# Rows of three GNN tiles in sixteen fetched by one-hot products

## What was changed

Tiles 0, 1 and 2 of group u = 3 of each trip are no longer gathered by GpSimd, which issues 13 gathers a trip and not 16. For each, SyncE loads a window of 384 consecutive table rows (three to a partition). VectorE makes three one-hots for the three tiles together out of the offset of each edge's row within its window, TensorE takes three f32 products of 272 columns per tile into PSUM, and ScalarE copies the result into the row buffer. The fetch of tile 0 stands in group u = 1, those of tiles 1 and 2 in u = 2, one ahead of `sums` and one behind it. The starts and offsets of the windows are computed once, when the sorted list is made, and go through HBM; a number that says that every edge lies within its window joins the guard.

```diff
+BY_PE, SPAN, FETCHED_IN = 3, 3, {1: (0,), 2: (1, 2)}
+WINDOW = SPAN * P
...
+                by_pe = t.keys[at].bitcast(I32)[:, SC - TG * P:SC - (TG - BY_PE) * P]
+                number, offset = (ow[n].rearrange("p (t e) -> p t e", t=BY_PE) for n in ("number", "offset"))
+                step(dve.tensor_scalar(ow["source"].bitcast(I32), by_pe, 8, 0x1FFF, ALU.arith_shift_right, ALU.bitwise_and))
+                step(dve.tensor_copy(ow["number"], ow["source"].bitcast(I32)))
+                step(dve.tensor_scalar(ow["start"], number[:, :, 0], float(NP - WINDOW), None, ALU.min))
+                step(dve.tensor_copy(ow["start_no"].bitcast(I32), ow["start"]))
+                step(dve.tensor_tensor(offset, number, ow["start"].unsqueeze(2).broadcast_to([P, BY_PE, P]), ALU.subtract))
+                step(dve.tensor_scalar(ow["offset_b"].bitcast(BF16), ow["offset"], -float(P), None, ALU.add))
+                step(dve.tensor_scalar(ow["number"], ow["number"], float(N), None, ALU.is_lt))
+                step(dve.scalar_tensor_tensor(ow["offset"], ow["offset"], float(WINDOW - 1), ow["number"], ALU.is_gt, ALU.mult))
+                dve.tensor_reduce(ow["beyond"], ow["offset"], AX.X, ALU.max).then_inc(windows_ready, 1)
...
                 dve.wait_ge(lanes_saved[GNN], 16)
+                dve.wait_ge(offsets_saved, 16)
+                dve.wait_ge(starts_saved, 16)
+                dve.wait_ge(beyond_saved, 16)
...
+    def by_pool(u):
+
+        return range(BY_PE if u == U - 1 else 0, TG)
...
-            for t in range(TG):
+            for t in by_pool(u):
                 eng.indirect_dma_start(out=rows[u][:, t, :], out_offset=None, in_=m.table[g],
...
+            if u == 0 and (not isinstance(i, int) or i):
+                fetch_offsets(i)
+            if u == 2 and (not isinstance(i, int) or i):
+                fetch_windows(i)
+
+        def fetch_offsets(i):
+            if not isinstance(i, int) or i:
+                eng.wait_ge(source_ready, i)
+            eng.dma_start(offsets, m.offsets[bass.ds(i, 1), :].rearrange("o (t e) -> o t e", t=BY_PE).broadcast_to([P, BY_PE, P])
+                          ).then_inc(offsets_in, 16)
+
+        def fetch_windows(i):
+            for t in range(BY_PE):
+                if not isinstance(i, int) or i:
+                    eng.wait_ge(fetched, (i - 1) * BY_PE + t + 1)
+                    alone(eng)
+                start = eng.value_load(m.start_of[0:1, bass.ds(i * BY_PE + t, 1)], min_val=0, max_val=NP - WINDOW)
+                eng.dma_start(windows[t], m.table[g][bass.ds(start, WINDOW), :].rearrange("(p r) w -> p r w", r=SPAN)
+                              ).then_inc(windows_in[t], 16)
...
         def group(i, u, more):
-            k = i * U + u
             if more(U):
-                eng.wait_ge(gathered[u], i * (16 * TG) + 16 * TG)
+                eng.wait_ge(gathered[u], (i + 1) * (16 * len(by_pool(u))))
                 alone(eng)
                 indices(i + 1, u)
+            for t in FETCHED_IN.get(u, ()):
+                move_row(i, t)
+
+        def move_row(i, t):
+            eng.wait_ge(fetched, i * BY_PE + t + 1)
+            if not isinstance(i, int) or i:
+                eng.wait_ge(summed, i * U)
+            eng.copy(rows[U - 1][:, t, :], ps_row).then_inc(moved, 1)
...
+        def source_one_hots(i):
+
+            if not isinstance(i, int) or i:
+                eng.wait_ge(fetched, i * BY_PE)
+            eng.wait_ge(offsets_in, i * 16 + 16)
+            for r in range(SPAN):
+                ins = eng.tensor_scalar(source_one_hot[r], offsets, f["own"][:, r:r + 1], None, ALU.is_equal)
+            ins.then_inc(source_ready, 1)
+
         def products(k, u, arrivals):
 
             o = u % 2
             eng.wait_ge(terms_at_edges, k + 1)
-            eng.wait_ge(gathered[u], arrivals * (16 * TG))
+            if u == U - 1:
+                eng.wait_ge(moved, arrivals * BY_PE)
+            eng.wait_ge(gathered[u], arrivals * (16 * len(by_pool(u))))
...
                 products(k + 2, (u + 2) % U, i + 1 + (u + 2) // U)
+            if u == 1 and more(U):
+                source_one_hots(i + 1)
             if more(1):
                 messages(k + 1, (u + 1) % U)
...
+        def fetch(i, t):
+
+            eng.wait_ge(source_ready, i + 1)
+            eng.wait_ge(windows_in[t], i * 16 + 16)
+            if not isinstance(i, int) or i or t:
+                eng.wait_ge(moved, i * BY_PE + t)
+            for r in range(SPAN):
+                last = nc.tensor.matmul(ps_row, source_one_hot[r][:, t, :], windows[t][:, r, :], start=r == 0, stop=r == SPAN - 1)
+            last.then_inc(fetched, 1)
...
             terms(k, u, word)
+            first, *others = FETCHED_IN.get(u, (None,))
+            if first is not None:
+                fetch(i, first)
             if not isinstance(k, int) or k >= 2:
                 sums(k - 2, (u - 2) % U)
+            for t in others:
+                fetch(i, t)
```

More of the change, by code:

```diff
@@ L142, in build @@
         m.lanes = {GNN: dram("gnn_lanes", (SC, P), BF16), FFN: dram("ffn_lanes", (FFN.cols, P), BF16)}
+        m.offsets, m.starts, m.beyond = dram("gnn_offsets", (P, BY_PE * P), BF16), dram("gnn_starts", (P, BY_PE), I32), dram("gnn_beyond", (P, 1))
         m.ranked = dram("ffn_ranked", (1 << FFN.log, P))
@@ L158, in build @@
         m.fits = sb("fits", [1, 1])
+        m.narrow = sb("narrow", [1, 1])
         m.terms = sb("terms", [P, NB + 1, 3, 2 * H], BF16)
@@ L169, in build @@
         m.h2 = sb("h2", [P, NB, H * FFN.wh])
+        in_row = m.h2[:, :, :].rearrange("p b k -> p (b k)")
+        m.start_of, m.beyond_row = in_row[0:1, 0:BY_PE * P].bitcast(I32), in_row[0:1, BY_PE * P:BY_PE * P + P]
         m.both = sb("both", [P, NB, 2 * H])
@@ L378, in sort_and_project @@
     ffn_lanes = mr["ffn_lanes"].bitcast(BF16)
+    ow = region(s["low"][:, SC + SC // 2:], [("source", BY_PE * P), ("number", BY_PE * P), ("offset", BY_PE * P), ("offset_b", BY_PE * P // 2),
+                                             ("start", BY_PE), ("start_no", BY_PE), ("beyond", 1)])
     ranked, ranked_saved, paired, pairs_in, expanded, expanded_turned = (sem("ffn_" + n) for n in (
@@ L382, in sort_and_project @@
     list_ready, list_saved, words_saved, words_in = (sem(n) for n in ("list_ready", "list_saved", "words_saved", "words_in"))
-    lanes_ready = sem("lanes_ready")
+    lanes_ready, windows_ready, starts_in, beyond_in = sem("lanes_ready"), sem("windows_ready"), sem("starts_in"), sem("beyond_in")
+    offsets_saved, starts_saved, beyond_saved = sem("offsets_saved"), sem("starts_saved"), sem("beyond_saved")
     lanes_saved = {g: sem(g.name + "_lanes_saved") for g in (GNN, FFN)}
@@ L560, in _ @@
             act.dma_start(m.lanes[GNN].rearrange("(p c) e -> p (c e)", p=P), gnn_lanes).then_inc(lanes_saved[GNN], 16)
+            act.wait_ge(windows_ready, 1)
+            act.dma_start(m.offsets, ow["offset_b"].bitcast(BF16)).then_inc(offsets_saved, 16)
+            act.dma_start(m.starts, ow["start_no"].bitcast(I32)).then_inc(starts_saved, 16)
+            act.dma_start(m.beyond, ow["beyond"]).then_inc(beyond_saved, 16)
             act.wait_ge(list_ready, 1)
@@ L566, in _ @@
             act.dma_start(m.blocks_of[GNN][:, :], m.words[GNN].rearrange("p w -> (p w)").unsqueeze(0)).then_inc(words_in, 16)
+            act.wait_ge(starts_saved, 16)
+            act.dma_start(m.start_of, m.starts.rearrange("p t -> (p t)").unsqueeze(0)).then_inc(starts_in, 16)
+            act.wait_ge(beyond_saved, 16)
+            act.dma_start(m.beyond_row, m.beyond.rearrange("p t -> (p t)").unsqueeze(0)).then_inc(beyond_in, 16)
             act.wait_ge(kv_summed, NB)
@@ L852, in _ @@
             dve.wait_ge(row_ready, NB)
-            least_v(dve, m, ps_s, least, v_ready, step, 1.0)
+            dve.wait_ge(starts_in, 16)
+            dve.wait_ge(beyond_in, 16)
+            step(dve.tensor_reduce(m.narrow[:, :], m.beyond_row, AX.X, ALU.max))
+            step(dve.tensor_scalar(m.narrow[:, :], m.narrow[:, :], 0.0, None, ALU.is_equal))
+            least_v(dve, m, ps_s, least, v_ready, step, m.narrow[:, :])
         @block.tensor
@@ L1483, in groups_near @@
                + [("lane_here", 1)] + [(f"index{u}", TG) for u in range(U)] + [(f"z{o}", TG * 2 * H) for o in range(2)])
+    f = region(m.weights[:, 3 * g.s * g.tp:], [(f"window{t}", SPAN * g.row) for t in range(BY_PE)]
+               + [(f"source_one_hot{r}", BY_PE * P) for r in range(SPAN)] + [("offsets", BY_PE * P // 2), ("own", SPAN)])
+    windows = [f[f"window{t}"].rearrange("p (r w) -> p r w", r=SPAN) for t in range(BY_PE)]
+    source_one_hot = [f[f"source_one_hot{r}"].rearrange("p (t e) -> p t e", t=BY_PE) for r in range(SPAN)]
+    offsets = f["offsets"].bitcast(BF16).rearrange("p (t e) -> p t e", t=BY_PE)
+    ps_row = m.four[:, 0:g.row]
     rows = [s[f"rows{u}"].rearrange("p (t w) -> p t w", t=TG) for u in range(U)]
@@ L1503, in groups_near @@
     start_step = n("start_step")
```

(10 more changed lines are left out.)

## The computation

```python
N, IN_DIM, OUT_DIM, HEADS = (6250, 256, 256, 4)        # 206,250 edges, self loops among them
Wh = (h @ W.T + b).reshape(N, HEADS, HEAD_DIM)
alpha_src = jnp.einsum('nhd,hd->nh', Wh, a_src)
alpha_dst = jnp.einsum('nhd,hd->nh', Wh, a_dst)
e = jax.nn.leaky_relu(alpha_src[idx_i] + alpha_dst[idx_j], NEG_SLOPE)
m = jax.ops.segment_max(e, idx_i, num_segments=N)
ex = jnp.exp(e - m[idx_i])
denom = jax.ops.segment_sum(ex, idx_i, num_segments=N)
att = ex / denom[idx_i]
out = jax.ops.segment_sum(att[:, :, None] * Wh[idx_j], idx_i, num_segments=N)
```

## Where the time went without the edit

| what | before |
| --- | --- |
| time, median of 3 runs | 4408.87 us (4408.58 to 4409.89) |
| the profiled execution: its time, its span | 4427.66 us, 4425.8 us |
| TensorE matmul busy | 3341.9 us (76%) |
| VectorE busy | 2872.2 us (65%) |
| GpSimd busy | 2436.1 us (55%) |
| ScalarE busy | 605.8 us (14%) |
| gathers of the GNN table, L1535 | 1712, 1622.8 us busy, 580.9 us idle before them |
| matmuls of the GNN sums, L1640 | 3424, 1247.5 us busy |
| matmuls of the GNN terms, L1632 | 5136, 421.4 us busy |

### One profiled run, no edit

One profiled execution on the slowest core, in us unless ns is written; L12 is line 12 of the kernel. 1 busy time (PEld: TensorE's weight loads), 2 busy tenths in 40 slices (PEclk: granted clock), 3 DMA queues, 4 the chain that ended last, 5 costly groups with the idle time before them and its releaser, 6 DMA issues. The chain is left out here.

```text
span 4425.8 us, 73389 instructions
## 1 busy us (share of the span) xinstructions
PE 3341.9 (76%) x18734; PEld 2450.5 (55%) x18735; DVE 2872.2 (65%) x6693; ACT 605.8 (14%) x1839; POOL 2436.1 (55%) x2585
## 2 busy tenths in 40 slices
PE   3987847457777777777777777775589999999980
PEld 2766636335555555555555555554557777777760
DVE  8988897766666666666666666664545455455549
ACT  5433312100000000000000000001511111111100
POOL 0000000067777777777777777774067777777760
PEclk7988978777777777877787777775589999999965
DMA  3110111245555555555555555558034333333327
GB/s 114 58 36 33 55 59 39 40 126 138 137 136 138 138 138 138 137 138 137 137 136 137 137 137 137 138 137 107 17 62 62 67 63 63 65 63 69 62 46 291
DMA packets 297454, 450.12 MB, mean 102 GB/s; under 512 B 71286, under 2 KB 227403, under 8 KB 297180
## 3 DMA queue, kind: packets, MB, share of 16 engines
q0 software_dynamic: 109600, 253.07, 25.7%
q1 hardware_dynamic: 159362, 165.71, 13.2%
q10 hardware_dynamic: 28346, 29.75, 2.3%
HBM read 392.75 MB, written 55.55 MB: 101 GB/s over the span
## 5 line engine op out<-in xcount | busy, mean ns | idle before, releaser
L1535 POOL DMA_INDIRECT slots<-gnn_table,slots x1712 | 1622.8, 948 | 580.9 <-issue 506.1
L1640 PE MATMUL bank<-slots 128*128 128x260 f32 x3424 | 1247.5, 528 | 1.9 <-DVE slots L1589 1.9
L1337 POOL DMA_INDIRECT slots<-ffn_table,slots x848 | 801.5, 945 | 436.2 <-issue 240.9
L1640 PEld LDWEIGHTS bank<-slots 128*128 128x128 f32 x3424 | 850.1, 260 | 166.5 <-DVE slots L1589 2.7
L1632 PE MATMUL four_banks<-terms,slots 128*128 x5136 | 421.4, 174 | 599.4 <-DVE slots L1589 555.4
L1632 PEld LDWEIGHTS four_banks<-terms,slots 128*128 128x128 bf16 x5136 | 313.5, 99 | 908.6 <-issue 836.2
L1589 DVE TENSOR_TENSOR slots<-slots,four_banks 128x1040 f32<-128x1040 f32 x428 | 529.4, 1237 | 14.7
L1597 DVE TENSOR_TENSOR acc<-acc,bank 128x260 f32 x856 | 361.9, 423 | 153.5 <-DVE acc L1597 112.3
L487 POOL DMA_INDIRECT acc<-ffn_ranked,slots x9 | 8.7, 967 | 774.5 <-DMA ffn_ranked<-acc 772.0
L1580 DVE TENSOR_TENSOR slots<-slots,four_banks 128x32 f32<-128x32 f32 x428 | 81.2, 190 | 478.7 <-DMA slots<-gnn_table,slots 477.1
L1568 DVE TENSOR_TENSOR slots<-four_banks,weights 128x512 f32<-128x512 f32 x428 | 294.2, 687 | 141.5 <-issue 141.5
(11 more groups left out here) (332 smaller groups left out, 3372.7 us busy)
## 6 DMA issues: line engine op xcount, KB each, us to landing
slots<-gnn_lanes SPq DMA_DIRECT2D x428, 128.0 KB, 3.2
slots<-gnn_table,slots POOLq DMA_INDIRECT x1712
slots<-ffn_lanes SPq DMA_DIRECT2D x212, 128.0 KB
expert_rows<-slots SPq DMA_DIRECT2D x48, 512.0 KB
wide<-expert_rows SPq DMA_DIRECT2D x12, 2048.0 KB, 9.9
slots<-ffn_table,slots POOLq DMA_INDIRECT x848
slots<-phi_q ACTq DMA_DIRECT2D x9, 1024.0 KB
gnn_table<-slots SPq DMA_DIRECT2D x49, 130.0 KB, 2.0
```

Source lines behind the costliest of these rows:

```text
L1337: eng.indirect_dma_start(out=rows[u][:, t, :], out_offset=None, in_=m.table[g], in_offset=bass.IndirectOffsetOnAxis(ap=slot_index[u][:, t: ...
L1535: eng.indirect_dma_start(out=rows[u][:, t, :], out_offset=None, in_=m.table[g], in_offset=bass.IndirectOffsetOnAxis(ap=slot_index[u][:, t: ...
L1640: last = nc.tensor.matmul(ps_sum[u % 2][t // g.tp], one_hot[u][:, t, :], rows[u][:, t, 0:g.acc], start=t % g.tp == 0, stop=t % g.tp == g.t ...
```

## Measured

The kernel now needs 1.7% more time.

| | before | after |
| --- | --- | --- |
| time, median of 4 runs each on the same chip | 4408.73 us (4407.94 to 4409.89) | 4487.87 us (4482.19 to 4490.23) |
| ratio | | 1.0168, 95% interval 1.0151 to 1.0184 |
| the profiled execution's span | 4425.8 us | 4486.8 us |
| TensorE matmul busy | 3341.9 us (76%) | 3525.6 us (79%) |
| VectorE busy | 2872.2 us (65%) | 2960.1 us (66%) |

The change made the kernel 79 us slower. The profiled execution of before was itself 19 us over its median, so the two traces show 61 us of it.

What follows compares the result with a forecast made beforehand. TensorE, its clock deciding, was to replace GpSimd as the GNN loop's limit: a 19.1 us trip saves 0.9 us 107 times, 96 us, less about 6 us for window list, saves and fill, giving 4,319 us, range 4,220 to 4,450.

Steps and rivals of the forecast that it cites:

- Thirteen gathers need 16.3 us of GpSimd: GNN loop, GpSimd: thirteen gathers a trip at 1.25 us each take 16.3 us, against 20.0 us for sixteen.
- TensorE becomes the limit, and the clock decides: GNN loop: with fetches TensorE needs 16.5 us a trip at the upper clock, 18.5 to 19 us at 0.88.
- the second limit: GNN loop: row-buffer recycling already fills the trip, and fetches put before sums lengthen it; trip taken as 19.1 us.
- the 400 us named at the beginning: GNN loop: what thirteen gathers would give back over 107 trips if TensorE and VectorE kept their pace.
- Nine fetch products at some 4.7 us a trip at the upper level: TensorE, GNN loop: eighteen passes of 272 columns cost some 4.7 us a trip, twice that at the lower clock.
- VectorE at about 14 us a trip: GNN loop: three added one-hots raise VectorE from 12.9 to about 14 us a trip; no limit, but in the chain.
- Today's work of TensorE at the upper level: TensorE's work a trip before the change, without fetches, put at 11.6 to 12 us at the upper clock level.
- The cost outside the loop: The window list, its saves and the fill cost about 6 us back.
- The other side: GNN loop: TensorE stays at clock 0.77, trip grows to 21 us, kernel ends near 4,520 us; slower given 0.30.

## Afterwards

### Why the prediction was wrong

The forecast was 4,319 us, 2% faster, with a range of 4,220 to 4,450 us; the kernel took 4487.87 us, 1.7% slower.

The main cause: the fetch products stand in TensorE's queue ahead of the sums that free the row buffers, and GpSimd waits for those sums before it may gather again. That wait was 0.16 us of a trip before the change and 5.16 us with it. Without the 0.30 us of issue that is counted in each such wait it rose by an estimated 4.3 us, more than the 3.75 us of busy and issue time that three gathers fewer took from GpSimd; the trip went from 20.06 to 20.61 us. With the same fetches put behind the sums, and nothing else changed, the kernel took 0.9806 of the time before, a trip of 19.05 us: the order is worth 1.56 us a trip, about 167 us over 107 trips, with what it does to the clock (0.94 in the loop and not 0.90). The Trainium skill ("PSUM — Partial Sum Buffer", Engine vs sequencer instructions) says that matmuls start and complete in program order; the trace agrees: in a trip read closely the sums begin only behind a fetch of 3.08 us, and the gather that needs their buffer waits 3.99 us.

Point by point:

- Thirteen gathers need 16.3 us of GpSimd: right. A gather still took 0.95 us and 0.30 us of issue.
- "TensorE becomes the limit, and the clock decides": wrong, and the step that failed: the trip was taken from the sum of TensorE's work at a mean clock, 18.5 to 19 us, and the wait for the row buffers was added to it as only 0.1 to 0.6 us. TensorE is busy for 81% of the loop at a mean clock of 0.90, a little more than the 0.88 that was forecast for it, and still the trip did not come down to 18.5 to 19 us. The step took a mean clock and a sum of busy time, where the path to the buffers goes through one stretch of each trip: the fetch of tile 0 and the sums behind it, which follow an idle time of 2.18 us, ran at a granted clock of 0.68 on the mean (0.50 to 0.55 in a trip read closely), and took 5.05 us on the mean of 59 trips. Three more f32 products a trip, put into that idle time for nothing but their activity, brought the stretch to a clock of 0.97 and 3.53 us, and the kernel to 0.9903 of the time before. The Trainium skill ("Perfetto Trace Analysis", Matmul Optimizations) says that "it's important that matmuls execute back-to-back in batches", because TensorE's power follows its use; that run agrees, with a trip of 19.47 us for more work against 20.61 us.
- The recycling of the buffers was named as "the second limit", which fetches ahead of the sums lengthen: the mechanism was right, but those 0.1 to 0.6 us were the mis-sized term, and it was the first limit. With the three gathers left out and no fetch at all the trip was 18.75 us, a wait for the sums of 3.15 us in it: only 1.31 of 3.75 us were to be had, so the 400 us named at the beginning were 140 us (that kernel took 4293.78 us, 130 us less than the one before beside it). The row that showed it, a gather group released by the sums just as it began, was read and not followed to the end.
- The loads of the windows had no term at all. They move 408 KB three times a trip; loaded once, ahead of the loop, the kernel took 0.9928 of the time before (19.60 us a trip), and the gathers of group u = 0 landed 0.67 us sooner.
- Nine fetch products at some 4.7 us a trip at the upper level: 337.4 us of busy time in 58.2 trips, 5.8 us at 0.90. VectorE at about 14 us a trip: 13.7 us. Both near enough, though a one-hot of 384 elements took 415 ns, over the 357 ns set as its most. Today's work of TensorE at the upper level was put at 11.6 to 12 us, where 14.8 us at 0.77 give 11.4: a slip without weight here. The cost outside the loop, about 6 us: the loop's first terms came 4.3 us later.
- The other side was named with a clock that stays at 0.77 and 21 us a trip. The trip was near that, the reason was not.

The three parts (order 1.56 us, clock 1.14 us, loads 1.0 us, each taken away alone) add up to more than the 1.86 us that the fetch costs over no fetch. They lie on one path, so each shortens the others: without the loads TensorE idles less and keeps its clock; behind the sums the low clock matters less. How much each would be worth on top of the others was not tried, and the run with one of three products (0.985) mixes amount and clock.

### What to carry to other kernels

Work that is moved to an engine with idle time costs more than its busy time if it is queued ahead of the instruction that frees someone's buffer; put the release first and the new work behind it, in the same idle time. Before an engine's issue time is counted as a gain, follow one buffer round its whole cycle (issue, landing, use, release): if that already fills the trip, most of the gain turns into waiting. Here the wait for the four buffers was only 0.16 us a trip, and with three gathers fewer and nothing in their place it was 3.15 us. A mean clock or a mean busy share says little about the one stretch on the path; look at the clock there.

### What the runs showed of the hardware

- More matmuls made the program quicker: nine f32 products of 272 columns a trip took 20.61 us a trip, twelve took 19.47 us, because the added ones kept TensorE at the upper clock level for the stretch that others wait for (a granted clock of 0.97 on the mean, 0.68 without them).
- With two thirds of the fetch products gone the granted clock fell from 0.90 to 0.82, and the sums went from 421 to 488 ns an instruction: part of the time saved on TensorE was given back by its own clock.
- SyncE's window loads, with which the core moved 179 GB/s at a DMA share of 0.63, delayed the landing of GpSimd's gathers by 0.67 us: 3.17 us, against 2.50 us with the windows loaded once, at 124 GB/s and a share of 0.48. With the loads in every trip five runs have 3.2 to 4.1 us, without them three have 2.0 to 2.5 us. By these shares the DMA engines were far from fully busy in both.
